# Third product of a two-layer graph kernel: its operand made from the normalised rows with d as a scale

### Which function is being tuned?

```python
def layernorm(x, eps=1e-5):
    m, v = mean(x, -1), var(x, -1)
    return (x - m) / sqrt(v + eps)

# x: 4096x128, adj: 4096x4096, all fp32
x_spec = adj.T @ x
x = layernorm(x + adj @ (exp(-evals * clip(t, 1e-8))[:, None] * x_spec))
d = adj.sum(axis=1) ** -0.5           # 0 where the sum is 0
h = (d[:, None] * adj * d[None, :]) @ x
x = layernorm(x + h @ W.T + b)
```

### What does the change do?

ScalarE no longer writes d times the normalised rows to `scaled` and copies that to the high part. It normalises `nodes` in place first, then writes the high part straight from `nodes` with d as the scale, in four operations of 128x128. VectorE makes the low part as `nodes` times d minus the high part, in four operations of 128x128 where there was one of 128x512, and the two small products d by rstd and d by shift are gone. The positions in ScalarE's order change as well: for group 0 the normalisation comes after bank 3 and the high part after bank 4.

```diff
@@ -194,8 +190,8 @@
                     act.wait_ge(bank_read, g + 1)
                 if G >= STATS:
                     act.wait_ge(products_done, (G - STATS + 1) * BANKS)
-                source = scaled[:, :, :] if pas == 2 else nodes[:, tiles_of(g), :]
-                act.activation(stat_high[G % STATS][:, :, :], source, ACT.Copy).then_inc(stat_high_ready, 1)
+                act.activation(stat_high[G % STATS][:, :, :], nodes[:, tiles_of(g), :], ACT.Copy)\
+                    .then_inc(stat_high_ready, 1)
 
             def evacuate(c):
                 pas, k = divmod(c, BANKS)
@@ -209,16 +205,15 @@
                     act.wait_ge(turned, c - EVACS + 1)
                 act.activation(evac[c % EVACS][:, :], psum[k][:, :], ACT.Copy).then_inc(evacuated, 1)
 
-            def scale(g):
-                act.wait_ge(scales_ready, g + 1)
-                if g:
-                    act.wait_ge(stat_ready, 2 * GROUPS + g)
-                for m in range(GROUP):
-                    last = act.activation(scaled[:, m, :], nodes[:, g * GROUP + m, :], ACT.Identity,
-                                          bias=d_shift[:, g, m:m + 1], scale=d_rstd[:, g, m:m + 1])
-                last.then_inc(scaled_ready, 1)
-                act.wait_ge(scaled_ready, g + 1)
-                stat_high_part(2 * GROUPS + g)
+            def scaled_high_part(g):
+                G = 2 * GROUPS + g
+                act.wait_ge(normed, g + 1)
+                act.wait_ge(products_done, (G - STATS + 1) * BANKS)
+                for m in range(GROUP):
+                    tile = g * GROUP + m
+                    last = act.activation(stat_high[G % STATS][:, m, :], nodes[:, tile, :], ACT.Copy,
+                                          scale=d_inv[:, tile:tile + 1])
+                last.then_inc(stat_high_ready, 1)
 
             def normalise(c):
                 g = c % GROUPS
@@ -227,6 +222,10 @@
                     last = act.activation(rows, rows, ACT.Identity, bias=shift[:, c, m:m + 1],
                                           scale=rstd[:, c, m:m + 1])
                 return last
+
+            def first_norm(g):
+                act.wait_ge(scales_ready, g + 1)
+                normalise(g).then_inc(normed, 1)
 
             def finish(k):
                 act.wait_ge(scales_ready, GROUPS + k + 1)
@@ -262,17 +261,17 @@
             for k in range(BANKS):
                 evacuate(BANKS + k)
                 if k == 3:
-                    scale(0)
-                if k == 5:
-                    normalise(0).then_inc(normed, 1)
+                    first_norm(0)
+                if k == 4:
+                    scaled_high_part(0)
                 split_high(PASS + LAST + HIGHS + k)
             for u in range(2 * PASS + HIGHS, 2 * PASS + LAST + HIGHS):
                 split_high(u)
                 g = (u - 2 * PASS) // BANKS + 1
-                if g < GROUPS and u % BANKS == 6:
-                    scale(g)
-                if g < GROUPS and u % BANKS == 7:
-                    normalise(g).then_inc(normed, 1)
+                if g < GROUPS and u % BANKS == (6 if g == 1 else 5):
+                    first_norm(g)
+                if g < GROUPS and u % BANKS == (7 if g == 1 else 6):
+                    scaled_high_part(g)
 
             for k in range(BANKS):
                 evacuate(2 * BANKS + k)
@@ -422,11 +421,21 @@
                                   high[u % HIGHS][:, :].bitcast(fp32), ALU.subtract).then_inc(low_ready, 1)
 
             def stat_low_part(G):
-                pas, g = divmod(G, GROUPS)
-                source = scaled[:, :, :] if pas == 2 else nodes[:, tiles_of(g), :]
+                g = G % GROUPS
                 dve.wait_ge(stat_high_ready, G + 1)
-                dve.tensor_tensor(stat_low[G % STATS][:, :, :], source,
+                dve.tensor_tensor(stat_low[G % STATS][:, :, :], nodes[:, tiles_of(g), :],
                                   stat_high[G % STATS][:, :, :].bitcast(fp32), ALU.subtract).then_inc(stat_ready, 1)
+
+            def scaled_low_part(g):
+                G = 2 * GROUPS + g
+                dve.wait_ge(stat_high_ready, G + 1)
+                for m in range(GROUP):
+                    tile = g * GROUP + m
+                    last = dve.scalar_tensor_tensor(out=stat_low[G % STATS][:, m, :], in0=nodes[:, tile, :],
+                                                    scalar=d_inv[:, tile:tile + 1],
+                                                    in1=stat_high[G % STATS][:, m, :].bitcast(fp32),
+                                                    op0=ALU.mult, op1=ALU.subtract)
+                last.then_inc(stat_ready, 1)
 
             def read_spectrum(k):
                 dve.wait_ge(turned, k + 1)
@@ -454,10 +463,6 @@
                 dve.wait_ge(rstd_ready, c + 1)
                 last = dve.scalar_tensor_tensor(out=shift[:, c, :], in0=moments[:, c, :, 0], scalar=-1.0,
                                                 in1=rstd[:, c, :], op0=ALU.mult, op1=ALU.mult)
-                if c < GROUPS:
-                    dve.tensor_tensor(d_rstd[:, c, :], rstd[:, c, :], d_inv[:, tiles_of(c)], ALU.mult)
-                    step_done(last)
-                    last = dve.tensor_tensor(d_shift[:, c, :], shift[:, c, :], d_inv[:, tiles_of(c)], ALU.mult)
                 last.then_inc(scales_ready, 1)
 
             def add_bias(g):
@@ -532,7 +537,7 @@
                 if k == 1:
                     scales(0)
                 if k == 4:
-                    stat_low_part(2 * GROUPS)
+                    scaled_low_part(0)
                 if k == 6:
                     dve.wait_ge(bank_read, BANKS + 2)
                     row_stats(1)
@@ -549,7 +554,7 @@
                 if u % BANKS == 5:
                     add_bias(h)
                 if u % BANKS == 7 and g < GROUPS:
-                    stat_low_part(2 * GROUPS + g)
+                    scaled_low_part(g)
 
             dve.wait_ge(bias_added, GROUPS)
             for k in range(BANKS):
```

More of the change, by code:

```diff
@@ L63, in spectral_gcn_kernel @@
         nodes = sb("nodes", [P, TILES, C])
-        scaled = sb("scaled", [P, GROUP, C])
         evac = [sb(f"evac{s}", [P, BANK]) for s in range(EVACS)]
@@ L86, in spectral_gcn_kernel @@
         shift = sb("shift", [P, NORMS, GROUP])
-        d_rstd = sb("d_rstd", [P, GROUPS, GROUP])
-        d_shift = sb("d_shift", [P, GROUPS, GROUP])
         psum = [ctx.enter_context(nc.psum_tensor(f"bank{k}", [P, BANK], fp32)) for k in range(BANKS)]
@@ L115, in spectral_gcn_kernel @@
         scales_ready = sem("scales_ready")
-        scaled_ready = sem("scaled_ready")
         normed = sem("normed")
```

### Where does the old version spend its time?

How to read it: one execution, slowest core, us unless ns; L and a number is a source line. 1 busy time by engine, 2 the same in 40 slices (tenths; PEclk the granted TensorE clock), 3 DMA queues, 4 the chain that set the end, 5 groups by cost and what they waited for, 6 DMA issues and landing times.

```text
span 561.2 us, 6481 instructions
## 1 busy us (share of the span) xinstructions
PE 540.6 (96%) x2432; PEld 447.8 (80%) x2432; DVE 496.2 (88%) x455; ACT 434.7 (77%) x402; POOL 40.2 (7%) x24
## 2 busy tenths in 40 slices
PE   2999999999999999999999999999999999999992
PEld 2888888888888888888888888888888888888881
DVE  3889899899898899888888888998999999998795
ACT  4878777878887967777777777879888978878646
POOL 0000000000000000500000000222022021020022
PEclk9999999999999999999999999999999999999997
DMA  8999999999999999999999999989999999994013
GB/s 284 424 419 420 422 420 417 423 419 420 420 420 421 422 420 422 422 420 420 422 419 417 420 419 421 361 322 337 374 394 415 402 370 378 399 364 196 0 39 113
DMA packets 30847, 208.19 MB, mean 371 GB/s; under 512 B 3680, under 2 KB 3936, under 8 KB 5984
## 3 DMA queue, kind: packets, MB, share of 16 engines
q1 hardware_dynamic: 30240, 207.63, 91.3%
q10 hardware_dynamic: 576, 0.15, 0.1%
HBM read 205.67 MB, written 2.10 MB: 370 GB/s over the span
## 4 chain that ended last, share of the span: by engine, by line
PE 92%; DVE 2%; issue 1%; POOL 1%; DMA 1%; ACT 1%; POOLq 0%; ACTq 0%; SPq 0%; DVEq 0%
PE bank L344 20%; PE bank L338 20%; PE bank L335 20%; PE bank L298 10%; PE bank L301 10%; PE bank L305 10%; PE bank L353 1%; POOL rstd L405 1%; DMA raw<-in_adj_dram 1%; DVE stats L446 1%; DVE moments L449 0%; ACT high L184 0%; PE bank L316 0%; PE bank L317 0%; PE bank L320 0%
## 5 line engine op out<-in xcount | busy, mean ns | idle before, releaser
L421 DVE TENSOR_TENSOR low<-raw,high 128x2048 fp32r<-128x2048 f32 x192 | 436.6, 2289 | 48.4 <-PE bank L344 20.0
L187 ACT ACTIVATE high<-raw 128x2048 fp32r<-128x2048 f32 x128 | 243.2, 1915 | 61.3 <-PE bank L344 59.6
L184 ACT ACTIVATE high<-raw 128x2048 fp32r<-128x2048 f32 x64 | 122.9, 1921 | 36.4 <-DMA raw<-in_adj_dram 36.4
L344 PE MATMUL bank<-low,stat_high 128*128 128x512 f32 x512 | 138.4, 392 | 0.0
L335 PE MATMUL bank<-high,stat_low 128*128 128x512 f32 x512 | 137.2, 390 | 0.0
L338 PE MATMUL bank<-high,stat_high 128*128 128x512 f32 x512 | 136.9, 389 | 0.0
L338 PEld LDWEIGHTS bank<-high,stat_high 128*128 128x128 f32 x512 | 96.1, 188 | 20.1
L335 PEld LDWEIGHTS bank<-high,stat_low 128*128 128x128 f32 x512 | 95.9, 188 | 20.0
L344 PEld LDWEIGHTS bank<-low,stat_high 128*128 128x128 f32 x512 | 95.0, 188 | 18.9
L298 PE MATMUL bank<-high,stat_low 128*128 128x512 f32 x248 | 67.6, 395 | 10.1 <-ACT high L184 10.1
L301 PE MATMUL bank<-high,stat_high 128*128 128x512 f32 x248 | 67.1, 393 | 0.0
(11 more groups left out here) (39 smaller groups left out, 123.9 us busy)
## 6 DMA issues: line engine op xcount, KB each, us to landing
raw<-in_adj_t_dram SPq DMA_DIRECT2D x128, 1024.0 KB, 8.4
raw<-in_adj_dram SPq DMA_DIRECT2D x64, 1024.0 KB, 21.2
nodes<-in_x_dram SPq DMA_DIRECT2D x8, 256.0 KB, 21.1
nodes<-in_x_dram SPq DMA_DIRECT2D x2, 1024.0 KB, 9.5
out_dram<-nodes SPq DMA_DIRECT2D x8, 256.0 KB, 2.1
w_t_sb<-in_w_t_dram ACTq DMA_DIRECT2D x1, 64.0 KB, 9.2
bias_row<-in_b_dram ACTq DMA_DIRECT2D x1, 64.0 KB, 10.3
evals_sb<-in_evals_dram ACTq DMA_DIRECT2D x1, 16.0 KB, 3.7
```

The lines of the kernel that those rows point to most:

```text
L184: act.activation(high[u % HIGHS][:, :], raw[u % RAWS][:, :], ACT.Copy, accum_out=row_parts[:, tile:tile + 1, h]).then_inc(high_ready, 1)
L187: act.activation(high[u % HIGHS][:, :], raw[u % RAWS][:, :], ACT.Copy).then_inc(high_ready, 1)
L344: mm = pe.matmul(psum[k][:, :], s_high[:, m, :], a_low[:, cols], start=False, stop=(g == GROUPS - 1 and m == GROUP - 1))
L421: dve.tensor_tensor(low[u % LOWS][:, :], raw[u % RAWS][:, :], high[u % HIGHS][:, :].bitcast(fp32), ALU.subtract).then_inc(low_ready, 1)
```

### How long did it take before?

| what | value |
|---|---|
| median of 3 runs | 562.15 us (562.08 to 563.08) |
| the profiled execution's own time | 563.05 us |
| its span | 561.2 us |
| TensorE matmuls (PE) busy | 540.6 us, 96% |
| VectorE (DVE) busy | 496.2 us, 88% |
| ScalarE (ACT) busy | 434.7 us, 77% |
| GpSimd (POOL) busy | 40.2 us, 7% |
| TensorE's share of the chain that ended last | 92% |

### What was predicted before the run?

The prediction took TensorE to bound the kernel where the change acts, busy 15.00 of 15 us in the third product. It summed 0.3 us lost and 0.1 to 0.4 gained to nothing: 562.1 us, range 561.3 to 563.0.

### Faster or slower?

About level: a run takes 0.19% more time than it did.

The changed kernel takes 563.58 us (median of 13 runs, 563.31 to 564.32), the kernel before 562.66 us beside it (13 runs, 562.0 to 563.62). The ratio is 1.0019, 95% interval 1.0011 to 1.0027: slower by about 0.9 us. The forecast was 562.1 us with a range from 561.3 to 563.0 us. It rested on the 562.15 us of the first three runs of the kernel before; that kernel took 562.66 us beside the changed one, so that about 0.5 us of the 1.5 us by which the forecast was low are not the change's.

A forecast was written before the change was run, and what follows sets the result against it.

The forecast's parts named there:

- VectorE comes out even, and its waits leave room: Third product, per group: 0.32 us saved against 0.1 to 0.4 us added; waits of 7.5 us, 6.2 for ScalarE, leave room.
- ready units before TensorE needs the next group: Third product: ScalarE's new high part is finished units ahead of TensorE's need for the next group.
- The cost of the four small VectorE operations: Low part, per group: four operations of 128 columns take 0.8 to 1.1 us, against 0.685 us for one.
- the saving beside it: VectorE, per group: two small operations of about 0.16 us each disappear, saving 0.32 us.
- The way in which it might end slower: Small operations take 0.5 us more per group than allowed; TensorE waits up to 0.4 us in seven groups: 565.0 us.
- The tail is untouched: After the third product's groups: the change leaves the kernel's final part as it was.
- The seam between the products: Bank 5's evacuation slides from 362.39 to about 363.5 us, TensorE may wait 0.3 us; bank 6 gets this back.
- TensorE bounds the stage of the groups: Third product: TensorE busy 15.00 of 15 us, so work taken from ScalarE or VectorE shortens nothing by itself.
- Within 0.2%: Whole kernel: time changes by at most 0.2%, chance 0.84; faster by more 0.06, slower by more 0.10.

### Why was the prediction wrong, and where it was right?

**The main cause.** The change made the kernel 0.9 us slower (ratio 1.0019, 1.0011 to 1.0027) because it moved ScalarE's normalising, for groups 2 to 7, to one unit earlier, where it has to wait for VectorE's scales (`shift`). ScalarE takes its instructions in order, so it stood still up to 5.08 us there, the next two tiles that it splits came late, VectorE waited about 0.7 us for each, and so the next scales came late as well. This loop took 22.34 us per group against TensorE's 21.76 us. VectorE entered the last eight units late and began the final additions (the third product added to the rows), a stage that it bounds, 1.61 us later relative to TensorE's last matmuls (14.89 us ahead of them in place of 16.50 us). Two runs show the position at work. With the two steps of ScalarE put one unit later and all operations of the change kept, the kernel took 562.22 us against 562.46 us before, and the 16.50 us were back. With nothing but the two positions moved in the old kernel it took 569.04 us. In the changed kernel the early position costs only together with the heavier low part: with that made by one VectorE operation, which leaves the scale d out, and the early position kept, the kernel took 561.99 us. No run moved only one of the two steps, so how much each contributes is open.

**"VectorE comes out even, and its waits leave room" failed, and it is the step that decided.** VectorE's 6.2 us of waiting for ScalarE were read as slack. They were the sign that ScalarE's high parts already came last there. And ScalarE's slot was checked against TensorE's need only ("ready units before TensorE needs the next group"), not against what ScalarE itself waits for. The trace of before had it, for the last group (ScalarE, then VectorE):

```profile
499.90 1.92 ACT L187 ACTIVATE high<-raw 128x2048 fp32r<-128x2048 f32 x1 [0.80 <-PE bank L344]
```

```profile
502.59 0.15 DVE L455 SCALAR_TENSOR_TENSOR shift<-moments,rstd 128x4 f32<-128x4 f32 x1
```

ScalarE was through with the split ahead of the new slot at 501.82 us (499.90 + 1.92), VectorE with `shift` only at 502.74 us: ScalarE would have had to wait at once, by 0.92 us. The Trainium skill, page "PSUM — Partial Sum Buffer", section "Engine vs sequencer instructions", says that the queues of ScalarE, VectorE and GpSimd are strict FIFO; the trace agrees: in the changed kernel no later split passed the normalising while that waited 5.08 us.

**The cost of the four small VectorE operations was somewhat short, and the saving beside it too large.** 0.8 to 1.1 us was allowed, 1.13 us was measured (347 ns for each), 0.45 us more than the one operation before. The two small operations saved were put at 0.32 us by their durations, but they overlap with their neighbours: from `shift` to the next split it was 0.27 us before and 0.07 us after, a saving of 0.20 us. So VectorE does not come out even, but has about 0.25 us more in each group (2.0 us in all, 496.2 and 498.2 us busy). Outside the loop this costs nothing (562.22 us with all of them). Inside the loop it matters: with the low part as one operation of 0.69 us, and d left out of it, a turn took 21.89 us and the kernel 561.99 us.

**The way in which it might end slower was half right.** It had VectorE falling behind for too much work, and TensorE waiting for low parts, ending at 565.0 us. VectorE did fall behind, by the waits and the added work of the loop together, but TensorE did not stop. The loss appeared where VectorE itself becomes the bound.

**"The tail is untouched" failed.** The operations of the final stage are, and its length is (27.3 and 27.4 us), but not its start. When group 7 alone got the later slots, the lag of groups 2 to 6 was made up before the tail and the kernel took 562.32 us.

**The seam between the products was right in its parts, off in its sum.** The evacuation of bank 5 was to slide by 1.1 us and make TensorE wait 0.3 us. It did slide, from 6.79 us after that of bank 3 (355.60 to 362.39 us) to 7.30 us (354.74 to 362.04 us), by 0.51 us, and TensorE did not wait for it: it ended at 362.62 us and TensorE's transposes of that bank began at 362.79 us. The high part took 1.27 us there; four operations at the 1.64 us of the old scalings would have been 0.37 us later, more than the 0.17 us that were left. The eight evacuations took 22.40 us in place of 22.78 us: 0.38 us won, where 0.3 us lost and 0.1 to 0.4 us won had been forecast. This gain of 0.38 us is read from traces and was not isolated by a run. The three kernels without the late start of the final additions (later slots for groups 2 to 7, later slots for group 7 alone, and the low part as one operation) have ratios of 0.9993 to 0.9995, with intervals that reach past 1.

**Right, and luck:** TensorE bounds the stage of the groups and stayed busy 15.00 of 15 us; less work on ScalarE (9 us in all) shortened nothing there. "Within 0.2%", with a chance of 0.84, fits the ratio of 1.0019, but only just, and the interval up to 1.0027 reaches beyond it. It is luck: the reasoning had no loss of this kind, and the 1.61 us lost were partly offset by the 0.38 us won at the seam.

### What carries over to other kernels?

When an instruction moves earlier on an in-order engine, look up in the trace when its inputs are ready and when the engine reaches the new slot; readiness for the final consumer is not enough. If two engines then wait for each other once per iteration, add up one turn of that loop from the durations and compare it with the pace of the engine that bounds the kernel. Here 23.1 us had been reckoned for the old kernel with the two positions moved, and 23.12 us were measured; 21.88 us for the changed kernel with the low part as one operation, and 21.89 us were measured. A lag that the bounding engine does not feel is still paid if the next stage belongs to the lagging one.

### What was not expected of the hardware?

ScalarE's operation on 128x128 with a per-partition scale alone took 386 ns, with per-partition scale and bias 481 to 484 ns. The Trainium skill, page "ScalarE: Activation LUTs", section "What ACT_TABLE_LOAD costs", gives about 93 ns for each such operand; the trace agrees, with 95 to 98 ns between the two, though the two operations differ in their function as well (Copy and Identity). For VectorE, cutting one operation of 512 columns (685 ns) into four of 128 with a scale (347 ns each, 1.13 us for the four) cost 0.45 us. The Trainium skill, page "VectorE: DVE Perf Modes", section "The TRN2 errata — SBUF-src ops pay a fixed extra latency per instruction", says that many small tiles pay a fixed latency each; these measurements agree in direction, though the operation changed along with the size.
